# Two feed-forward layers around an attention layer on 8 cores: free choice of PSUM bank and a new order on every engine

## The edit

It does four things. PSUM is one tensor of eight banks, and tables say which bank each tile of each sequence has; two banks side by side hold the scores. The orders of all engines are written out one operation at a time, with explicit waits, and operations of different layers and sequences alternate. The high and low matmuls of a product are helpers of their own, so that work that needs only the high half can go earlier. Work changes engines: the low halves of the second and the attention weights from GpSimd to VectorE (one operation in place of two), the zero fills of `vf` and `qk` from GpSimd to ScalarE, some norms and stack copies from VectorE to ScalarE, some adapter copies and sums from ScalarE to VectorE. The adapter copies and the transposed tiles are now made per sequence. The first weight load is two transfers.

```diff
-        m.psH = [ps(f"psH{i}", [P, 2, 2 * LEN]) for i in two]
-        m.psY = ps("psY", [P, 2, ST, 2 * P])
-        m.psT = ps("psT", [P, 2 * LEN])
-        bank = ps("psB", [P, 2 * LEN])
+        m.ps = ctx.enter_context(nc.psum_tensor("ps", [P, BANKS, BANK], F32))
...
+        att = Attention(nc, ctx, "att", m, {
+            "xT": [6, 7, 1, 2],
+            "v": [0, 7, 6, 5],
...
+            "stack": [[[7, 4], [6, 0]], [[4, 7], [4, 1]], [[2, 7], [4, 2]], [[7, 1], [7, 4]]],
+            "scores": [
+                [3, 6, 2, 2, 5, 2, 5, 1],
+                [3, 5, 3, 5, 4, 3, 5, 5],
+                [4, 6, 4, 6, 1, 3, 5, 2],
+                [6, 2, 2, 0, 5, 0, 2, 5],
...
         def _(pool):
-            pool.wait_ge(second_there, 16)
-            pool.tensor_scalar(w2_sc[:, :, :], second_in[:, :, :], WS, None, ALU.mult).then_inc(w2_scaled, 1)
-            pool.wait_ge(w2_scaled, 1)
-            pool.wait_ge(w2_hi, 1)
-            pool.tensor_tensor(m.w2l[:, :, :], w2_sc[:, :, :], m.w2h[:, :, :], ALU.subtract).then_inc(w2_made, 1)
-            pool.memset(m.vf[:, :, :, :, :, :], 0.0).then_inc(att_prep, 1)
-            pool.tensor_scalar(aw_sc[:, :], aw_in[:, :], WS, None, ALU.mult).then_inc(att_prep, 1)
-            pool.tensor_tensor(m.awl[:, :], aw_sc[:, :], m.awh[:, :], ALU.subtract).then_inc(att_prep, 1)
...
         def _(dve):
+            dve.wait_ge(w2_hi, 1)
+            low_part(m.w2l[:, :, :], m.w2h[:, :, :], second_in[:, :, :], WS, w2_made)
+            dve.wait_ge(aw_hi, 1)
+            low_part(m.awl[:, :], m.awh[:, :], aw_in[:, :], WS, aw_made)
...
         def _(act):
+            act.activation(m.vf[:, 1, :, :, :, :].rearrange("p t u r c -> p (t u) (r c)")[:, :, HD + 1:64],
+                           warm[:, HD + 1:64].unsqueeze(1).broadcast_to([P, ST * NH // 2, 63 - HD]), ACT.Copy).then_inc(zeros, 1)
+            act.activation(m.qk[:, :, 0, :, 3, :], warm[:, :].rearrange("p (t h c) -> p t h c", t=ST, c=FD), ACT.Copy).then_inc(zeros, 1)
...
+            act.wait_ge(ff1.rstd, 3)
+            f1.norm(2)
...
         def _(pe):
+            f1.xT(2)
+            f1.second_hi(0, 1)
+            f1.second_lo(0, 1)
...
+            a.scores(0, 0)
+            pe.wait_ge(att.xT_lo, 2)
+            a.scores(0, 1)
+            a.project_hi(1, 0)
...
+            pe.wait_ge(ff1.zs, 4)
+            f1.zsT(2, 3)
+            pe.wait_ge(att.squares, 2)
+            f1.zsT(2, 2)
...
+            pe.wait_ge(att.masked, 14)
+            a.head_sums(1, 2)
+            pe.wait_ge(att.masked, 16)
+            a.head_sums(1, 3)
+            pe.wait_ge(att.squares, 17)
+            a.scores(2, 2)
...
+            f2.xT(0)
+            f2.xT(1)
+            pe.wait_ge(att.sums, 6)
+            pe.wait_ge(att.masked, 30)
+            a.head_sums(3, 2)
```

More of the change, by code:

```diff
@@ new lines, in routing, with item_routing @@
+    def routing(self, r):
+        items = self.rounds[r]
+        twos = [s for layer, s in items if layer == 2]
+        if not twos:
+            own = self.m.ps[:, self.banks["gates"][r], 0:len(items) * ST * SB]
+            return own.rearrange("p (i t c) -> p i t c", t=ST, c=SB)
+        if len(twos) == 1:
+            return self.y_bank(twos[0])[:, :, D:D + len(items) * SB].rearrange("p t (i c) -> p i t c", c=SB)
+        return None
+    def item_routing(self, r, i):
+        layer, s = self.rounds[r][i]
+        if self.routing(r) is None:
+            return self.y_bank(s)[:, :, D:D + SB]
+        return self.routing(r)[:, i, :, :]
@@ L411, in __init__ @@
         self.hi_again = sem("hi_again")
+        self.hi_again_act = sem("hi_again_act")
         self.stack_ps = sem("stack_ps")
-        self.stacks = [sem(f"stacks{half}") for half in range(2)]
+        self.stack_dve = sem("stack_dve")
+        self.stack_act = sem("stack_act")
         self.v_ps = sem("v_ps")
         self.v_hi = sem("v_hi")
+        self.v_full_act = sem("v_full_act")
+        self.v_full = sem("v_full")
         self.v_lo = sem("v_lo")
@@ new lines, in bank, with qk_bank, stack_bank, v_bank @@
+    def bank(self, what, *index):
+        b = self.banks[what]
+        for i in index:
+            b = b[i]
+        return self.m.ps[:, b, :]
+    def qk_bank(self, b, which):
+        return self.bank("qk", b, which).rearrange("p (t h c) -> p t h c", t=ST, c=FD)
+    def stack_bank(self, b, which, half):
+        return self.bank("stack", b, which, half).bitcast(F16).rearrange("p (u n) -> p u n", n=LEN)
+    def v_bank(self, b):
+        return self.bank("v", b)[:, 0:LEN].rearrange("p (t h c) -> p t h c", h=NH, c=HD)
@@ L639, in stack, with scores @@
-            for u in range(4 * half, 4 * half + 4):
+            for n in range(4):
+                u = 4 * half + n
                 for t in range(ST):
                     rows = m.qk[:, t, which, 2 * u:2 * u + 2, :, :].rearrange("p h k c -> p (h k c)")
-                    last = e.transpose(m.psSt[:, u, t * P:(t + 1) * P], rows, m.ident16[:, :])
+                    last = e.transpose(self.stack_bank(b, which, half)[:, n, t * P:(t + 1) * P], rows, m.ident16[:, :])
             last.then_inc(self.stack_ps, 1)
-        def scores(b, p, k, first):
-            if k >= 2 or not first:
-                e.wait_ge(self.squares, 8 * b + k - 1)
-            if k % 4 == 0:
-                e.wait_ge(self.stacks[k // 4], 2 * b + 2)
+        def scores(b, k):
+            p = b % 2
@@ new lines, in _ @@
+            a.mask(2, 3)
+            pool.wait_ge(att.squares, 21)
+            a.mask(2, 4)
+            pool.wait_ge(att.squares, 22)
+            a.mask(2, 5)
+            pool.wait_ge(att.squares, 23)
+            a.mask(2, 6)
+            pool.wait_ge(att.squares, 24)
+            a.mask(2, 7)
+            pool.wait_ge(ff2.variance, 2)
+            f2.rstd_and_shift(1)
+            pool.wait_ge(att.squares, 25)
+            a.mask(3, 0)
+            pool.wait_ge(att.squares, 26)
+            a.mask(3, 1)
@@ L926, in _ @@
+            f2.rstd_and_shift(3)
+            pool.wait_ge(ff2.y_read, 1)
+            f2.residual(2)
         @block.vector
@@ new lines, in _ @@
+            a.v_lo(0)
+            dve.wait_ge(att.stack_ps, 1)
+            a.stack(0, 0, 0)
+            dve.wait_ge(att.stack_ps, 3)
+            a.stack(0, 1, 0)
+            dve.wait_ge(ff1.z2_ps, 4)
+            f1.logits(3)
+            dve.wait_ge(att.xT_hi, 2)
+            a.xT_lo(1)
+            dve.wait_ge(ff1.exps, 4)
+            f1.gates(3)
+            a.stack(0, 1, 1)
+            dve.wait_ge(att.qk_hi, 3)
+            a.qk_lo(1, 0)
+            dve.wait_ge(att.qk_hi, 4)
+            a.qk_lo(1, 1)
@@ new lines, in _ @@
+            f1.residual(3)
+            dve.wait_ge(ff1.done, 3)
+            a.stats(3)
+            dve.wait_ge(att.stack_ps, 8)
+            a.stack(1, 1, 1)
+            dve.wait_ge(att.stats, 4)
+            a.mean_var(3)
+            a.stack(1, 1, 0)
+            dve.wait_ge(att.sums_ps, 2)
+            a.sums(0, 0)
+            a.norm(2)
+            dve.wait_ge(att.rstd, 4)
+            a.norm(3)
+            dve.wait_ge(att.xT_hi, 3)
+            a.xT_lo(2)
+            dve.wait_ge(att.sums_ps, 4)
@@ new lines, in _ @@
+            dve.wait_ge(ff2.stats, 1)
+            f2.mean_var(0)
+            dve.wait_ge(att.sums_ps, 8)
+            a.sums(1, 1)
+            a.hi_again(3, 0)
+            a.hi_again(3, 1)
+            dve.wait_ge(ff2.rstd, 1)
+            f2.norm(0)
+            dve.wait_ge(att.ytok_ps, 2)
+            a.normalise(1)
+            dve.wait_ge(att.stack_ps, 13)
+            a.stack(3, 0, 0)
+            dve.wait_ge(att.yT_hi, 2)
+            a.yT_lo(1)
+            dve.wait_ge(att.stack_ps, 15)
@@ L1038, in _ @@
+            a.stack(3, 1, 0)
+            dve.wait_ge(att.out_ps, 2)
             a.residual(1)
+            a.stack(3, 0, 1)
+            dve.wait_ge(att.done, 2)
             f2.stats(1)
+            dve.wait_ge(ff2.stats, 2)
             f2.mean_var(1)
-            f2.add_eps(1, 2)
-            f2.norm(1)
-            a.normalise(2)
+            dve.wait_ge(att.v_hi, 4)
+            a.v_full(3)
+            dve.wait_ge(att.sums_ps, 10)
+            a.sums(2, 0)
+            dve.wait_ge(att.v_full, 3)
@@ L1044, in _ @@
+            a.v_lo(3)
+            dve.wait_ge(att.sums_ps, 12)
+            a.sums(2, 1)
+            dve.wait_ge(att.ytok_ps, 3)
+            a.normalise(2)
+            dve.wait_ge(att.sums_ps, 14)
+            a.sums(3, 0)
+            dve.wait_ge(att.yT_hi, 3)
+            a.yT_lo(2)
+            dve.wait_ge(ff2.xT_hi, 1)
             f2.xT_lo(0)
-            f2.gates(0, between=[(a.yT_lo, 2)])
+            dve.wait_ge(ff2.xT_hi, 2)
+            f2.xT_lo(1)
+            dve.wait_ge(att.out_ps, 3)
@@ L1073, in _ @@
+            dve.wait_ge(ff2.y_ps, 4)
             f2.residual(3)
@@ new lines, in _ @@
+            act.wait_ge(att.qk_ps, 2)
+            a.qk_hi(0, 1)
+            act.wait_ge(att.v_ps, 1)
+            a.v_hi(0)
```

(191 more changed lines are left out.)

1651 lines of the change are left out of this document (919 added, 732 removed).

## What the kernel has to compute

```python
x = x + 0.5 * ffn(layernorm(x), ...)      # ff1
x = x + attention(layernorm(x), ...)      # att
x = x + 0.5 * ffn(layernorm(x), ...)      # ff2

def mole(x, W, b, A, Bm, Rw):             # 3 experts of rank 8; ffn = mole(relu(mole(x, 128->512)), 512->128)
    gates = softmax(x @ Rw)
    return x @ W + b + (1/8) * sum_e gates[e] * (x @ A[e]) @ Bm[e]

# attention: 16 heads, 16 features per head for q and k, 8 for v
A = tril(phi(q) @ phi(k).T)               # phi: Taylor features, so A = ((1 + s)**2 + 1)/2 with s = q.k/4
y = A @ v / (row sums of A) ; y @ Wo
```

## The kernel as it stood

| | us |
|---|---|
| median of 3 runs | 104.15 (103.81 to 104.93) |
| span of the profiled execution (core 0) | 102.5 |
| spans of the 8 cores | 100.5 to 102.5 |
| PE busy | 88.8 (87%) |
| DVE busy | 76.6 (75%) |
| ACT busy | 60.7 (59%) |
| POOL busy | 45.2 (44%) |

### Its profile

How to read it: one execution, slowest core, us unless ns; L and a number is a source line. 1 busy time by engine, 2 the same in 40 slices (tenths; PEclk the granted TensorE clock), 3 DMA queues, 4 the chain that set the end, 5 groups by cost and what they waited for, 6 DMA issues and landing times.

```text
span 102.5 us, 2820 instructions; the slowest of 8 cores (100.5 to 102.5 us)
## 1 busy us (share of the span) xinstructions
PE 88.8 (87%) x1107; PEld 64.6 (63%) x1107; DVE 76.6 (75%) x254; ACT 60.7 (59%) x124; POOL 45.2 (44%) x75
## 2 busy tenths in 40 slices
PE   5949936999997857999999998998999999999850
PEld 1316725997985744567467775774656789799720
DVE  4766989678898998986655648589466599987861
ACT  6025425705816949786978688669994355276040
POOL 5524589996022137383472338447954110102000
PEclk9999999599999999999999999999999999999985
DMA  2996000000000000000000000000000000001004
GB/s 57 140 252 235 2 0 0 6 3 3 0 0 6 0 3 0 0 6 0 0 6 0 0 6 0 0 10 0 0 6 0 0 0 6 0 0 51 6 7 147
DMA packets 1821, 2.46 MB, mean 24 GB/s; under 512 B 208, under 2 KB 1328, under 8 KB 1808
## 3 DMA queue, kind: packets, MB, share of 16 engines
q1 hardware_dynamic: 1808, 2.28, 8.7%
HBM read 1.76 MB, written 0.52 MB: 22 GB/s over the span
## 4 chain that ended last, share of the span: by engine, by line
PE 41%; DVE 31%; ACT 8%; issue 6%; DMA 6%; POOL 3%; SPq 2%; DVEq 0%; ACTq 0%
PE psH L593 10%; PE psB L593 8%; DMA x_sb<-x 6%; PE psH L642 6%; DVE ff_hl L213 5%; PE psY L291 4%; PE psH L291 4%; ACT G L523 4%; DVE att_xn L456 3%; PE psT L593 3%; DVE ff_xn_sb L161 2%; PE psY L593 2%; DVE ff_zg L203 2%; POOL ff_rs L275 2%; DVE ff_zs_sb L204 2%
## 5 line engine op out<-in xcount | busy, mean ns | idle before, releaser
L582 POOL TENSOR_SCALAR_AFFINE_SELECT G<-G 128x512 f32<-128x512 f32 x32 | 20.4, 641 | 16.3 <-ACT G L523 15.6
L523 ACT ACTIVATE G<-psH 128x768 f32<-128x768 f32 x16 | 13.1, 818 | 3.2 <-PE psH L593 3.1
L593 PE MATMUL psB<-G,vf 128*32 128x256 f32 (+1 forms) x256 | 13.7, 332 | 0.4 <-POOL G L582 0.4
L523 ACT ACTIVATE G<-psY 128x768 f32<-128x768 f32 x16 | 13.2, 825 | 0.2 <-PE psY L593 0.2
L213 DVE SCALAR_TENSOR_TENSOR ff_hl<-psH,ff_hh 128x512 f16<-128x512 f32 x15 | 10.0, 682 | 1.1 <-ACT ff_hh L255 1.0
L593 PEld LDWEIGHTS psB<-G,vf 128*32 128x32 f32 x256 | 6.7, 109 | 5.7 <-issue 2.1
L275 POOL TENSOR_TENSOR ff_rs<-ff_ve,neg_half 128x2 f32<-128x2 f32 x8 | 6.1, 769 | 9.3 <-DVE ff_ve L155 9.3
L291 PE MATMUL psY<-w2l,ff_hh 128*128 128x155 f16 x56 | 10.0, 247 | 0.0
L291 PE MATMUL psY<-w2h,ff_hh 128*128 128x155 f16 x56 | 10.0, 247 | 0.0
L255 ACT ACTIVATE ff_hh<-psH 128x512 f16<-128x512 f32 x15 | 8.2, 598 | 2.9 <-PE psH L291 2.9
L642 PE MATMUL psH<-ident,qk 128*128 128x128 f16 x128 | 8.9, 219 | 0.3 <-DVE qk L468 0.3
(11 more groups left out here) (175 smaller groups left out, 238.1 us busy)
## 6 DMA issues: line engine op xcount, KB each, us to landing
x_sb<-x SPq DMA_DIRECT2D x4, 128.0 KB, 4.6
out_x<-x_sb SPq DMA_DIRECT2D x4, 128.0 KB, 1.7
aw_in<-attention SPq DMA_DIRECT2D x1, 384.0 KB, 6.3
second_in<-second SPq DMA_DIRECT2D x1, 310.0 KB, 6.4
first_in<-first SPq DMA_DIRECT2D x1, 269.5 KB, 4.5
stack_in<-stack SPq DMA_DIRECT2D x1, 192.0 KB, 5.5
stack_in<-stack SPq DMA_DIRECT2D x1, 48.0 KB, 5.9
```

The source lines that it names most:

```text
L523: e.activation(m.G[:, k, :, 0:SW], m.psS[k % 2][:, :, 0:SW], ACT.Square, bias=1.0, scale=0.25 / (WS * WS)).then_inc(self.squares, 1)
L582: e.affine_select(out=g, in_=g, compare_op=ALU.is_ge, fill=0.0, base=0, pattern=[[0, SP], [1, P]], channel_multiplier=-1).then_inc(self.ma ...
L593: return e.matmul(out, lhsT, rhs, start=start, stop=stop, skip_group_check=True, **kw)
```

## Timing with the edit

Run time went down by 3.5%.

| | before | after |
|---|---|---|
| device time, median, same chip | 104.35 us (103.81 to 104.93, 4 runs) | 100.68 us (100.56 to 100.94, 4 runs) |
| ratio | | 0.965 [0.960, 0.970] |
| span of the profiled execution, core 0 | 102.5 us | 98.9 us |
| spans of the 8 cores | 100.5 to 102.5 us | 97.6 to 98.9 us |

What follows compares the result with a forecast made beforehand. The prediction took TensorE to bound attention (busy 38.50 of 40 us from 40 to 80 us), but not the stretches around it. It summed 104.15 - 1.5 - 1.8 - 0.7 - 1.5 + 0.5 = 99.2 us, range 95.5 to 103.5.

Steps and rivals of the forecast that it cites:

- Start: First stretch, 10 to 20 us: third norm and transpose no longer wait behind GpSimd's work; 1.5 us less, partly by clock staying up.
- Seam: From ff1 to attention, 30 to 40 us: filled with alternating work of both layers, taking back 1.8 of 2.2 us idle.
- Inside attention: TensorE, 40 to 80 us: free banks remove the waits for squares, taking back 0.7 of 1.5 us idle.
- ff2: Begins between the last scores, with gates on a less crowded VectorE: 1.5 us less, an estimate.
- Added VectorE work: Two low halves cost VectorE about 2 us, the single adapter copies some more; 0.5 us of it on the path.
- The way to slower: Fixed order misfits real durations; TensorE waits for late squares, losing 0.4 us at some fifteen places: 106 us; slower, chance 0.09.

## Review

### Why the prediction was right in its direction and too large in its size

The prediction was 99.2 us; measured were 100.68 against 104.35, 3.7 us faster instead of 5.

**The main cause, as the runs show it.** The gain has two parts of about the same size. One is work taken off GpSimd, the low halves of two weights and the zero fills: with only that moved, in the old order, the kernel took 0.980 of the time before, and its trace shows that GpSimd no longer held small VectorE subtractions for 1.0 to 1.3 us each. The other is the rest of the change, the new order and the free banks with the smaller moves between VectorE and ScalarE: with the low halves and fills back on GpSimd it took 0.986. The product is 0.967, all together measured 0.965; the ratios are known to 0.5 to 0.9%. The second part is a balance of larger amounts. The seam from ff1 to attention, once filled, is some 2.7 us shorter (with TensorE made to finish ff1 first, the kernel was 2.9% slower). The two stretches that hold most of attention's scores and head sums are some 2.8 us shorter (with scores held to two ahead of their squares, the kernel was 2.0% slower). Against it, the stretch behind the seam is 0.6 us longer, the last part some 1.1 us or more, and the start, without the moves off GpSimd, 2.5 us.

**The total is nearer than its terms.** The start gave 1.3 us less than predicted and ff2 about 3 us less, as it became longer instead of shorter; the seam and attention together gave over 2 us more. That these misses have opposite signs and partly cancel is luck, not foresight.

**Start, predicted -1.5 us: the moves mattered by another way, and the new order gave most of it back.** The prediction said that the inverse roots of the first layer stood behind GpSimd's low half. They did not: GpSimd ended the low half at 13.50 and began the roots at 13.78, when VectorE's variances came. VectorE was late because it had been held: a 96-column subtraction of two tensors in SBUF, 0.26 us otherwise, took 1.30 us, until the low half was done, on all eight cores; on seven a later one took 1.58 us beside the second low half. With the work put back into the new order the same kind of subtraction took 1.58 us, from 24.58 to 26.16, while GpSimd's ran from 24.41 to 26.05; in the kernel after and in the one with only this work moved it never took more than 0.26 in that part. The norms on VectorE were longer too, in the kernel before 0.34 us alone, and in ff1 and ff2 0.63 at the median and up to 1.21 beside GpSimd; operations that read one tensor from SBUF and one from PSUM were not (0.68 us either way). Over the first 30 us these two kinds of VectorE operation, gates and norms, took 3.6 us longer than alone before, and 0.4 us after (medians of the cores).

The Trainium skill, page "SBUF — State Buffer", section "Who interferes with whom", says that VectorE and GpSimd share one pair of SBUF ports as an exclusive lock, and that a VectorE instruction with two SBUF inputs contends with a GpSimd instruction that reads SBUF, and so does `tensor_scalar`, in which the norms are written, in its 2-port modes. The trace agrees in that the held subtraction ends 0.11 us after GpSimd's, each time. In one place the trace looks otherwise: beside a GpSimd scaling of 2.14 us that had begun 0.06 us before it, the same subtraction took 0.87 us and ended 1.2 us before the scaling did, so it was slowed but not held to the scaling's end.

In the new order this work off GpSimd was worth 2.8 us at the start, but the new order without it is 2.5 us slower there than the old (30.07 against 27.52 us for the first 14 us of matmul work), which no run took apart. So the start is only 0.2 us shorter. Nor did the clock stay up, as the prediction had it: core 0 was granted 0.57 of the clock between 10 and 15 us, most of it the lower of the two levels (1.2 GHz, not 2.4), behind an idle stretch of TensorE of 1.8 us, and 256-column matmuls were 0.21 us apart there against 0.11 later. Its span is 98.9 us; core 1, with a mean clock of 0.987 against 0.952, took 97.6. Over the executions and cores the mean granted clock was 0.98 in either kernel, so the clock explains nothing of the gain.

**Seam, predicted -1.8 us: right.** Measured were -2.7 us there, and +0.6 in the stretch behind. In the window from 30 to 40 us TensorE is busy 8.97 us instead of 7.84, while VectorE is as full as before (9.19 against 9.11).

**Inside attention, predicted -0.7 us: the sign right, the cause mostly another, the size four times too small.** The two stretches with most scores and head sums went from 31.6 to 28.8 us. The prediction took the idle time of TensorE between 40 and 80 us, 1.5 us by busy time, for all that could be had, and waits for squares for its cause. Those waits were 0.6 us, and the idle time fell by 0.5 us. Busy time hid the rest: a 256-column matmul is recorded as busy for 0.27 us while the next one starts 0.11 us after it, so a delay of 0.1 us leaves no gap. Where TensorE changes between scores, head sums and other matmuls it loses 0.09 to 0.12 us each time. Before there were 58 such changes, 7.5 us lost at them, after 42 and 5.6 us: 16 changes fewer account for 1.7 us over the whole of attention. That is read from the spacings of the matmuls and shown by no run alone: with head sums and scores alternated again, ten changes more, the whole 3.7 us was lost, of which the changes are about 1.1 and the rest is engines that waited for one another. The free banks are needed for the new order, which has no waits for squares (with scores held to two ahead it has 3.4 us of them).

The Trainium skill, page "TensorEngine Tiling (Array Packing)", section "Key Properties", says that a change of tiling mode drains TensorE. The trace agrees: the scores (64 rows), the head sums (32 columns) and full matmuls follow each other with 0.09 to 0.10 us lost, 0.12 us from head sums, while from an f16 to an f32 matmul, both full, nothing is lost (0.11 us from start to start, as within the kind).

**ff2, predicted -1.5 us: the step that failed.** It was to be shorter because it begins between the last scores and its gates meet a less crowded VectorE. It does begin there, and TensorE reached its last 7 us of matmul work 4 to 5 us earlier than before. But that work then took 14.23 instead of 12.48 us (with the cut elsewhere the difference is smaller, 0.6 us at least). What ends the kernel is the chain of the last sequence, from its attention residual through norm, gates and two products to the end: 16.9 us before (85.62 to 102.5), 17.6 us after (81.28 to 98.9). The prediction itself called the end of ff2 a chain that the change leaves as it is; it left that out of the sum. In the middle of the eight cores the residual comes 4.5 us earlier, and from there to the end it is 16.8 us before (16.7 to 16.9) and 17.9 after (17.6 to 18.0): 2.9 and 3.5 us to the transposes of the norm, which now goes by way of GpSimd's shift and ScalarE, and 13.9 and 14.4 us behind them. Work of other sequences that is done earlier does not shorten it, and where TensorE had filled the wait with that work it is now idle (busy 13.14 instead of 14.89 of 15 us between 80 and 95 us). VectorE, which was to be less crowded, is not: 13.03 of 15 us against 12.88. Moving the last sequence's norm back from ScalarE to VectorE changed nothing that could be measured (0.970 against 0.965, within the intervals).

**Added VectorE work, predicted +0.5 us: not measured by itself.** The two low halves are 0.80 and 0.96 us on VectorE. In the old order, with only that work moved, both lie in the chain of waits of core 0. In the new order neither does. So the half microsecond is neither confirmed nor refuted.

**The way to slower.** The prediction's rival, orders that do not fit the durations, did not come true, but it is real: one pattern of swaps between head sums and scores made it so, and the kernel took 1.001 of the time before, with more waits between the engines.

### What to carry to other kernels

Ask of work on GpSimd not only who waits for its result but which VectorE operations run beside it: a small operation that reads two SBUF tensors, or a norm, can take several times as long (1.58 us in place of 0.26, 1.21 in place of 0.34), and the chain of waits then shows a long VectorE step or "issue", not GpSimd. Before a gain is booked for the end of a kernel, follow the last sequence from its last dependence: work done earlier for the others only turns into idle time unless that chain gets shorter. And where banks are given out freely and orders fixed by hand, the two are one change: holding the scores to two ahead, with nothing reordered, took back more than half of the gain. And idle time is not all that TensorE can lose: compare the starts of neighbouring matmuls of different kinds as well.

### What the runs showed of the hardware

- A 96-column VectorE subtraction of two SBUF tensors took 0.26 us alone and 1.30 to 1.59 us when it met a GpSimd subtraction that had begun 0.16 to 0.36 us before; it ended 0.11 us after it, on every core. Beside a GpSimd scaling begun 0.06 us before, it took 0.87 us and ended long before the scaling.
- Changing between scores, head sums and full matmuls cost TensorE 0.09 to 0.12 us each time, unseen in its busy share.
- In after the granted clock was low once early, on five of the eight cores, and on every core from about 95 us on, where TensorE has little left. The mean clock of each core of after:

```profile
core 0: 98.9 us, clock 0.952
core 1: 97.6 us, clock 0.987
...
```

The same program had the low stretch from 7 to 14 us on core 0 and none on core 1. In the kernel before, 256-column matmuls were also 0.21 us apart between 8.5 and 10.4 us while the profile's windows give the clock as 1.00. The first record of the clock in that trace begins at 10.61 us, where the spacing falls to 0.11: ahead of the first record, a printed clock of 1.00 says nothing.
